# The router's weight on the silu instead of on the product, in a transformer block with routed experts

## The chip, the cores and the metric

The kernel runs on one core of a Trainium2 chip. The core has TensorE (PE, matrix products), VectorE (DVE), ScalarE (ACT), GpSimd (POOL) and SyncE (SP, which here only issues transfers). Each engine works through its own list of instructions in order; semaphores tie the lists together. The metric is device microseconds from the start to the end of the program, as a median of executions.

## The reference

The input is x, 8 batches of 512 tokens with 128 channels, float32. Each batch passes an attention block and a feed-forward block, each with a residual and a layer norm:

```python
x = _layernorm(x + _L0_attn_ref(x, ...), axis=-1)
x = _layernorm(x + _L0_ffn_ref(x, ...), axis=-1)
```

The attention is of the linear kind: q, k and v for 16 heads of 8 channels, k and v each layer-normed per head, a matrix of 8x8 per head from k and v, then two projections with a gelu between. The feed-forward block has one shared expert pair and 64 routed experts of 64 hidden units, of which a router gives six to each token, with weights comb (tokens x experts):

```python
shared = jax.nn.silu(x @ sg_w.T) * (x @ su_w.T) @ sd_w.T
...
h = jax.nn.silu(jnp.einsum('th,eih->eti', x, eg_w)) * jnp.einsum('th,eih->eti', x, eu_w)
routed = jnp.einsum('eti,ehi,te->th', h, ed_w, comb)
```

So a hidden unit is silu(gate) * up * comb, and the three factors may be multiplied in any order.

## The kernel before

Everything stays on chip but the inputs and outputs. Channels or hidden units lie on the 128 partitions and a batch's 512 tokens along the free axis. The experts are taken two at a time, so that a batch is 33 steps: step 0 is the shared pair (no weight), steps 1 to 32 the routed ones. To keep float32 accuracy each product is three matmuls on a high part (`_hi`, a rounding to the matmul's format) and a low part (`_lo`, the rest).

A step runs over five engines. TensorE: gate and up, three matmuls of 512 columns each, into two pairs of PSUM banks that alternate (`gate_up`). ScalarE: `silu` from the gate bank into SBUF (`gate_act`, L583). VectorE: the product of silu and the up bank (`product`, L887). GpSimd: the product times `comb`, the router's weight (`scale`, L800; in the last step of the last batch VectorE does it, `scale_last`). ScalarE: the high part (`hidden_hi`, L592). VectorE: the low part, as hid - hid_hi (`hidden_lo`, L901). TensorE: `down`, three matmuls that add into y_ps, three steps after the step's gate (LAG = 3). In step 32 two downs, of steps 29 and 30, follow each other without a gate between.

The order on each engine is written out. In step k ScalarE does silu(k), then hid_hi(k-1); VectorE does product(k), then hid_lo(k-1); GpSimd does scale(k); TensorE does gate(k), up(k), down(k-3). Up(k) waits until the product two steps before has read its bank.

Between these, tables (`PE_AT`, `ACT_AT`, `POOL_AT`, `DVE_AT`, `KV_ROOTS`, `LN_ROOTS`) put the next batch's attention and the last batch's layer norm. An entry (step, place) says behind which piece of a step the work stands: AHEAD of silu or product, AMID (behind them), or BEHIND hid_hi, hid_lo or down. So the key and value norms stand in steps 5 to 10 (square roots by Newton steps, L938 to L950, tiny VectorE operations), k-transposed-times-v in 13 and 14, the attention's output with `add_x` (L1021), `split_att` (L650) and `rest_att` (L1025) in 16, gelu (L654, which makes ScalarE load another table, and silu load its own again) in 18, the second projection in 21, the layer norms' Newton steps in 22 to 24, norm and transposes in 25 and 26, the norm of the output (L620) in 28, and the router (L1050 to L1117) from 28 to 32. The last batch has no next one and skips the attention.

The silus, hids and products lie in three buffers each (R = 3). The functions that the diff touches, with what calls them:

Of the kernel before, what the change touches and what calls it, by code (L numbers as in the profile page):

```python
# [6 lines left out]
def post_ln_block(  # L7
# [38 lines left out]
    NS = moe_w.shape[2] // P  # L46
# [3 lines left out]
    PIECES = [(0, 0), (1, 0), (0, 1), (1, 1), (0, 2), (2, 0), (2, 1), (2, 2), (1, 2)]  # L50
# [6 lines left out]
    R = 3  # L57
# [4 lines left out]
    with ctx:  # L62
# [12 lines left out]

        work = sb("work", [P, 3 * R, T])
        silu = [work[:, i, :] for i in range(R)]
        prod = [work[:, 2 * R + i, :] for i in range(R)]
        hid = [work[:, R + i, :] for i in range(R)]
        stage = [work[:, 3 * i:3 * i + 3, :].rearrange("p a t -> p (a t)")[:, 0:PC * P]  # L80
                 .rearrange("p (j h) -> p j h", h=P) for i in range(3)]
# [83 lines left out]
        comb = sb("comb", [P, T])  # L165
# [17 lines left out]
        s_whi, s_wlo = sem("weights_hi"), sem("weights_lo")  # L183
# [25 lines left out]
        def wait(eng, which, value):  # L209

            if not (isinstance(value, int) and value <= 0):
                eng.wait_ge(which, value)

        def chunks_done(b, step):

            return b * NS + (step + 1)
# [23 lines left out]
        def scaled_done(b, step):  # L240

            return b * (NS - 1) + step
# [333 lines left out]
        def _(act):  # L576

            def gate_act(b, side, first, step):
                act.wait_ge(s_gate, chunks_done(b, step))
                if first and step == 0:  # L580
                    act.wait_ge(s_wlo, len(PIECES) - 2)
                wait(act, s_prod, chunks_done(b, step - R))
                act.activation(silu[step % R], banks(side, step)[0][:, :], ACT.Silu)\  # L583
                    .then_inc(s_silu, 1)

            def hidden_hi(b, step):
                if step == 0:
                    act.wait_ge(s_prod, chunks_done(b, 0))
                else:
                    act.wait_ge(s_scaled, scaled_done(b, step))  # L590
                wait(act, s_down, chunks_done(b, step - R))
                act.copy(hid_hi[step % R][:, :], hid[step % R]).then_inc(s_hhi, 1)  # L592

# [199 lines left out]
        def _(pool):  # L793
            def scale(b, step):

                pool.wait_ge(s_prod, chunks_done(b, step))  # L796
                if step == 1:
                    pool.wait_ge(s["comb"], b + 1)
                wait(pool, s_hlo, chunks_done(b, step - R))
                pool.tensor_tensor(hid[step % R], prod[step % R], comb[:, :],  # L800
                                   ALU.mult).then_inc(s_scaled, 1)

            def rest(out, whole, hi, done):
# [7 lines left out]
            def batch(b, side, first, last):  # L811
                n = b + 1
                for step in range(NS):

                    if step >= 1 and not (last and step == NS - 1):
                        scale(b, step)
                    here = (step, BEHIND)
                    if not last:
                        if POOL_AT["rest_kn"] == here:
                            rest_kn(n)  # L820
# [50 lines left out]
        def _(dve):  # L871

            def product(b, side, first, step):

                dve.wait_ge(s_silu, chunks_done(b, step))
                dve.wait_ge(s_up, chunks_done(b, step))
                if step == 0:
                    wait(dve, s_hlo, chunks_done(b, -R))
                    if first:
                        dve.wait_ge(s_wlo, len(PIECES) - 1)  # L880
                else:
                    if first and step == 1:
                        dve.wait_ge(s_wlo, len(PIECES))

                    wait(dve, s_scaled, scaled_done(b, step - R) if step > R
                         else scaled_done(b - 1, NS - R + step % R))
                dve.tensor_tensor((hid if step == 0 else prod)[step % R], silu[step % R],  # L887
                                  banks(side, step)[1][:, :], ALU.mult).then_inc(s_prod, 1)

            def scale_last(b, step):  # L890

                dve.wait_ge(s_prod, chunks_done(b, step))
                dve.wait_ge(s["comb"], b + 1)
                dve.wait_ge(s_scaled, scaled_done(b, step - 1))
                wait(dve, s_hlo, chunks_done(b, step - R))
                dve.tensor_tensor(hid[step % R], prod[step % R], comb[:, :],
                                  ALU.mult).then_inc(s_scaled, 1)

            def hidden_lo(b, step):
# [275 lines left out]
            def batch(b, side, first, last):  # L1175
                for step in range(NS):
                    between(b, side, first, last, (step, AHEAD))
                    product(b, side, first, step)
                    if last and step == NS - 1:
                        scale_last(b, step)  # L1180
                    between(b, side, first, last, (step, AMID))
                    if step >= 1:
                        hidden_lo(b, step - 1)
                    elif not first:
                        hidden_lo(b - 1, NS - 1)
                    between(b, side, first, last, (step, BEHIND))
# [171 lines left out]
```

## Time and profile before

| what | value |
|---|---|
| runs, us | 789.51, 800.32, 789.0; median 789.51 |
| profiled execution, us | 790.66 |
| its span, first to last instruction | 788.9 us, 11495 instructions |
| busy: PE, DVE, ACT, POOL | 88%, 83%, 54%, 54% of the span |
| mean granted TensorE clock | 0.976 |
| weighing L800 on GpSimd | 255 times, 377.3 us, 1489 ns each |
| hid_lo L901 on VectorE | 264 times, 261.2 us, 989 ns each |
| product L887 on VectorE | 248 times 681 ns, 16 more from other banks |
| hid_hi L592 and silu L583 on ScalarE | 264 times 622 ns; 248 times 596 ns |

Durations that are named with a start are of the batch between 337 and 428 us. A row of a timeline has its start, its duration, engine, line, operation, what it writes from what it reads with shapes, and, in brackets, how long its engine sat idle before it and who ended that. A row of the waits has who waited for whom. An operation that could not begin because another engine held something is in the trace as a longer duration, not as idle time. All rows name tiles without their number: `work` holds silu, product and hid alike, so the line tells which is meant.

### The profile page before, as it was taken

To read this page: it belongs to the slowest core of one execution; us is meant where nothing else is said; L and a number is where in the kernel's file an instruction comes from. 1 tells how busy PE (TensorE), PEld (TensorE's weight loads), DVE (VectorE), ACT (ScalarE), POOL (GpSimd) and SP (SyncE) were. 2 spreads that over 40 slices of the span, in tenths; PEclk is the share of its full clock that TensorE was granted. 3 is DMA by queue.
4 is the path that set the end of the run, shared out by engine and by line. 5 is a ranking of instruction groups with operands and counts; after the bars stand their busy time and mean duration, and the time that the engine had idled before them with its cause. 6 is when DMAs were issued, how large, how long until landed. Compare 5 with 4: busy or idle time off the path is not lost.

```text
span 788.9 us, 11495 instructions
## 1 busy us (share of the span) xinstructions
PE 697.4 (88%) x3049; PEld 543.3 (69%) x3049; DVE 656.6 (83%) x1268; ACT 428.0 (54%) x867; POOL 422.4 (54%) x287
## 2 busy tenths in 40 slices
PE   7668989898998889898998989968898979989994
PEld 6557767676776667676776767756676757768873
DVE  6887987989888988879878897869978898787675
ACT  4334457554765457554664547534475546645653
POOL 4535556546554565545564465534656455636762
PEclk9987999999999999999999999989999999999999
DMA  5320000000010000000000000000000000000000
GB/s 204 114 73 1 0 15 0 1 1 1 1 28 2 0 2 1 27 2 0 1 0 27 0 0 0 27 5 1 1 1 27 2 0 2 1 15 0 1 4 25
DMA packets 7168, 12.05 MB, mean 15 GB/s; under 512 B 576, under 2 KB 4672, under 8 KB 7104
## 3 DMA queue, kind: packets, MB, share of 16 engines
q1 hardware_dynamic: 6816, 11.04, 4.3%
q8 instruction: 22, 0.36, 0.2%
q10 hardware_dynamic: 288, 0.30, 0.2%
q14 instruction: 42, 0.34, 0.2%
HBM read 9.25 MB, written 2.10 MB: 14 GB/s over the span
## 4 chain that ended last, share of the span: by engine, by line
issue 56%; POOL 22%; PE 10%; DVE 8%; ACT 2%; POOLq 1%; DMA 1%; DVEq 0%; ACTq 0%; SPq 0%
POOL work L800 21%; POOL kn L804 1%; PE y_ps L325 1%; DVE work L887 1%; DMA xt<-x_t_in 1%; POOLq L796 1%; PE y_ps L327 1%; PE y_ps L326 1%; DVE tmp L948 1%; DVE tmp L946 1%; PE a_ps L325 1%; ACT hid_hi L592 1%; PE up_ps L327 1%; PE gate_ps L325 1%; PE gate_ps L326 1%
## 5 line engine op out<-in xcount | busy, mean ns | idle before, releaser
L800 POOL TENSOR_TENSOR work<-work,comb 128x512 f32<-128x512 f32 x255 | 377.3, 1489 | 317.6 <-DVE work L887 293.0
L901 DVE TENSOR_TENSOR hid_lo<-work,hid_hi 128x512 fp32r<-128x512 f32 x264 | 261.2, 989 | 65.8 <-ACT hid_hi L592 64.8
L592 ACT CAST hid_hi<-work 128x512 fp32r<-128x512 f32 x264 | 164.3, 622 | 219.3 <-POOL work L800 213.3
L887 DVE TENSOR_TENSOR work<-work,up_ps 128x512 f32<-128x512 f32 x248 | 168.8, 681 | 21.6 <-ACT work L583 8.1
L583 ACT ACTIVATE work<-gate_ps 128x512 f32<-128x512 f32 x248 | 147.8, 596 | 44.0 <-PE gate_ps L327 43.1
L325 PE MATMUL y_ps<-hid_hi,moe_hi 128*128 128x512 f32 x264 | 111.1, 421 | 46.4 <-ACT hid_hi L592 43.8
L325 PEld LDWEIGHTS y_ps<-hid_hi,moe_hi 128*128 128x128 f32 x264 | 50.0, 189 | 81.2 <-ACT hid_hi L592 64.3
L327 PE MATMUL y_ps<-hid_hi,moe_lo 128*128 128x512 f32 x264 | 105.0, 398 | 0.0
L326 PE MATMUL y_ps<-hid_lo,moe_hi 128*128 128x512 f32 x264 | 104.4, 396 | 0.0
L325 PE MATMUL up_ps<-xn_hi,moe_hi 128*128 128x512 f32 x248 | 100.0, 403 | 4.6 <-DVE work L887 4.3
L325 PE MATMUL gate_ps<-xn_hi,moe_hi 128*128 128x512 f32 x248 | 98.7, 398 | 0.0
L326 PE MATMUL gate_ps<-xn_lo,moe_hi 128*128 128x512 f32 x248 | 97.8, 394 | 0.0
L326 PE MATMUL up_ps<-xn_lo,moe_hi 128*128 128x512 f32 x248 | 97.6, 393 | 0.0
L327 PE MATMUL up_ps<-xn_hi,moe_lo 128*128 128x512 f32 x248 | 97.2, 392 | 0.0
L327 PE MATMUL gate_ps<-xn_hi,moe_lo 128*128 128x512 f32 x248 | 97.1, 391 | 0.0
L325 PEld LDWEIGHTS up_ps<-xn_hi,moe_hi 128*128 128x128 f32 x248 | 46.5, 188 | 24.4 <-DVE work L887 15.1
L327 PEld LDWEIGHTS y_ps<-hid_hi,moe_lo 128*128 128x128 f32 x264 | 50.1, 190 | 11.8
L326 PEld LDWEIGHTS y_ps<-hid_lo,moe_hi 128*128 128x128 f32 x264 | 50.2, 190 | 5.6
L325 PEld LDWEIGHTS gate_ps<-xn_hi,moe_hi 128*128 128x128 f32 x248 | 46.9, 189 | 10.2
L327 PEld LDWEIGHTS gate_ps<-xn_hi,moe_lo 128*128 128x128 f32 x248 | 46.6, 188 | 10.6
L327 PEld LDWEIGHTS up_ps<-xn_hi,moe_lo 128*128 128x128 f32 x248 | 46.6, 188 | 10.6
L326 PEld LDWEIGHTS gate_ps<-xn_lo,moe_hi 128*128 128x128 f32 x248 | 46.8, 189 | 10.2
(179 smaller groups left out, 911.0 us busy)
## 6 DMA issues: line engine op xcount, KB each, us to landing
work<-moe_w_in SPq DMA_DIRECT2D x9, 704.0 KB, 4.1
xt<-x_t_in SPq DMA_DIRECT2D x8, 256.0 KB, 2.7
out<-z_out SPq DMA_DIRECT2D x8, 256.0 KB, 2.3
shared<-proj_in SPq DMA_DIRECT2D x1, 352.0 KB, 3.1
row<-rows_in ACTq DMA_DIRECT2D x1, 288.0 KB, 6.0
col<-cols_in ACTq DMA_DIRECT2D x1, 7.0 KB, 3.3
```

Source lines behind the costliest of these rows:

```text
L325: pe.matmul(out, w_hi, m_hi, start=start, stop=False)
L326: pe.matmul(out, w_hi, m_lo, start=False, stop=False)
L327: return pe.matmul(out, w_lo, m_hi, start=False, stop=stop)
L583: act.activation(silu[step % R], banks(side, step)[0][:, :], ACT.Silu)\
L592: act.copy(hid_hi[step % R][:, :], hid[step % R]).then_inc(s_hhi, 1)
L796: pool.wait_ge(s_prod, chunks_done(b, step))
L800: pool.tensor_tensor(hid[step % R], prod[step % R], comb[:, :], ALU.mult).then_inc(s_scaled, 1)
L804: pool.tensor_tensor(out, whole, hi, ALU.subtract).then_inc(done, 1)
L887: dve.tensor_tensor((hid if step == 0 else prod)[step % R], silu[step % R], banks(side, step)[1][:, :], ALU.mult).then_inc(s_prod, 1)
L901: dve.tensor_tensor(hid_lo[step % R][:, :], hid[step % R], hid_hi[step % R][:, :], ALU.subtract).then_inc(s_hlo, 1)
L946: last = dve.scalar_tensor_tensor(r, y, -0.5, y, ALU.mult, ALU.mult)
L948: last = dve.tensor_tensor(r, r, v, ALU.mult)
```

## The change

GpSimd multiplies the silu by comb, into the buffers that held the product, and VectorE multiplies that by the up bank and writes hid. In step 0, which has no weight, VectorE takes the silu itself, as before. GpSimd's wait for the product becomes a wait for the silu, hid_hi's wait for GpSimd becomes one for the product, and the product waits for GpSimd and for up. The waits that keep a buffer from being overwritten move with them: silu(k) waits for GpSimd's weighing(k-3), the weighing for product(k-3). In the first batch GpSimd also waits for the last piece of weights to be split, which VectorE did before.

```diff
@@ -75,7 +75,7 @@
 
         work = sb("work", [P, 3 * R, T])
         silu = [work[:, i, :] for i in range(R)]
-        prod = [work[:, 2 * R + i, :] for i in range(R)]
+        weighed = [work[:, 2 * R + i, :] for i in range(R)]
         hid = [work[:, R + i, :] for i in range(R)]
         stage = [work[:, 3 * i:3 * i + 3, :].rearrange("p a t -> p (a t)")[:, 0:PC * P]
                  .rearrange("p (j h) -> p j h", h=P) for i in range(3)]
@@ -579,15 +579,17 @@
                 act.wait_ge(s_gate, chunks_done(b, step))
                 if first and step == 0:
                     act.wait_ge(s_wlo, len(PIECES) - 2)
-                wait(act, s_prod, chunks_done(b, step - R))
+                if step == R:
+                    act.wait_ge(s_prod, chunks_done(b, 0))
+                elif step > R:
+                    act.wait_ge(s_scaled, scaled_done(b, step - R))
+                else:
+                    wait(act, s_scaled, scaled_done(b - 1, NS - R + step))
                 act.activation(silu[step % R], banks(side, step)[0][:, :], ACT.Silu)\
                     .then_inc(s_silu, 1)
 
             def hidden_hi(b, step):
-                if step == 0:
-                    act.wait_ge(s_prod, chunks_done(b, 0))
-                else:
-                    act.wait_ge(s_scaled, scaled_done(b, step))
+                act.wait_ge(s_prod, chunks_done(b, step))
                 wait(act, s_down, chunks_done(b, step - R))
                 act.copy(hid_hi[step % R][:, :], hid[step % R]).then_inc(s_hhi, 1)
 
@@ -793,11 +795,11 @@
         def _(pool):
             def scale(b, step):
 
-                pool.wait_ge(s_prod, chunks_done(b, step))
+                pool.wait_ge(s_silu, chunks_done(b, step))
                 if step == 1:
                     pool.wait_ge(s["comb"], b + 1)
-                wait(pool, s_hlo, chunks_done(b, step - R))
-                pool.tensor_tensor(hid[step % R], prod[step % R], comb[:, :],
+                wait(pool, s_prod, chunks_done(b, step - R))
+                pool.tensor_tensor(weighed[step % R], silu[step % R], comb[:, :],
                                    ALU.mult).then_inc(s_scaled, 1)
 
             def rest(out, whole, hi, done):
@@ -812,6 +814,8 @@
                 n = b + 1
                 for step in range(NS):
 
+                    if first and step == 1:
+                        pool.wait_ge(s_wlo, len(PIECES))
                     if step >= 1 and not (last and step == NS - 1):
                         scale(b, step)
                     here = (step, BEHIND)
@@ -872,28 +876,23 @@
 
             def product(b, side, first, step):
 
-                dve.wait_ge(s_silu, chunks_done(b, step))
                 dve.wait_ge(s_up, chunks_done(b, step))
                 if step == 0:
-                    wait(dve, s_hlo, chunks_done(b, -R))
+                    dve.wait_ge(s_silu, chunks_done(b, step))
                     if first:
                         dve.wait_ge(s_wlo, len(PIECES) - 1)
                 else:
-                    if first and step == 1:
-                        dve.wait_ge(s_wlo, len(PIECES))
-
-                    wait(dve, s_scaled, scaled_done(b, step - R) if step > R
-                         else scaled_done(b - 1, NS - R + step % R))
-                dve.tensor_tensor((hid if step == 0 else prod)[step % R], silu[step % R],
+                    dve.wait_ge(s_scaled, scaled_done(b, step))
+                wait(dve, s_hlo, chunks_done(b, step - R))
+                dve.tensor_tensor(hid[step % R], (silu if step == 0 else weighed)[step % R],
                                   banks(side, step)[1][:, :], ALU.mult).then_inc(s_prod, 1)
 
             def scale_last(b, step):
 
-                dve.wait_ge(s_prod, chunks_done(b, step))
-                dve.wait_ge(s["comb"], b + 1)
+                dve.wait_ge(s_silu, chunks_done(b, step))
                 dve.wait_ge(s_scaled, scaled_done(b, step - 1))
-                wait(dve, s_hlo, chunks_done(b, step - R))
-                dve.tensor_tensor(hid[step % R], prod[step % R], comb[:, :],
+                wait(dve, s_prod, chunks_done(b, step - R))
+                dve.tensor_tensor(weighed[step % R], silu[step % R], comb[:, :],
                                   ALU.mult).then_inc(s_scaled, 1)
 
             def hidden_lo(b, step):
@@ -1175,9 +1174,9 @@
             def batch(b, side, first, last):
                 for step in range(NS):
                     between(b, side, first, last, (step, AHEAD))
-                    product(b, side, first, step)
                     if last and step == NS - 1:
                         scale_last(b, step)
+                    product(b, side, first, step)
                     between(b, side, first, last, (step, AMID))
                     if step >= 1:
                         hidden_lo(b, step - 1)
```

The order of the instructions on each engine stays but for the last step of the last batch; what moves is what they wait for. VectorE in steps 15 to 17 of the first batch (L887 is the product, L901 hid_lo, L1021 and L1025 the attention's addition and its low part), before:

```order
L887 TENSOR_TENSOR work<-work,up_ps 128x512 [waits scaled_done,up_ready,silu_done]
L901 TENSOR_TENSOR hid_lo<-work,hid_hi 128x512 [waits hid_hi_done]
L887 TENSOR_TENSOR work<-work,up_ps 128x512 [waits scaled_done,up_ready,silu_done]
L1021 TENSOR_TENSOR shared<-xt,a_ps 128x512 [waits s_attp]
L901 TENSOR_TENSOR hid_lo<-work,hid_hi 128x512 [waits hid_hi_done]
L1025 TENSOR_TENSOR att_lo<-shared,att_hi 128x512 [waits s_atthi]
L887 TENSOR_TENSOR work<-work,up_ps 128x512 [waits scaled_done,up_ready,silu_done]
```

and after the change, with lines that are one less from 900 on:

```order
L887 TENSOR_TENSOR work<-work,up_ps 128x512 [waits hid_lo_done,scaled_done,up_ready]
L900 TENSOR_TENSOR hid_lo<-work,hid_hi 128x512 [waits hid_hi_done]
L887 TENSOR_TENSOR work<-work,up_ps 128x512 [waits hid_lo_done,scaled_done,up_ready]
L1020 TENSOR_TENSOR shared<-xt,a_ps 128x512 [waits s_attp]
L900 TENSOR_TENSOR hid_lo<-work,hid_hi 128x512 [waits hid_hi_done]
L1024 TENSOR_TENSOR att_lo<-shared,att_hi 128x512 [waits s_atthi]
L887 TENSOR_TENSOR work<-work,up_ps 128x512 [waits hid_lo_done,scaled_done,up_ready]
```

The product's wait for `silu_done` (ScalarE) has become one for `scaled_done` (GpSimd); what stands behind it in the list is the same. ScalarE in steps 15 to 19 of that batch (L583 silu, L592 hid_hi, L650 the cast of att, L654 gelu), before:

```order
L583 ACTIVATE work<-gate_ps 128x512 [waits prod_done,gate_ready]
L592 CAST hid_hi<-work 128x512 [waits down_done,scaled_done]
L650 CAST att_hi<-shared 128x512 [waits s_att]
L583 ACTIVATE work<-gate_ps 128x512 [waits prod_done,gate_ready]
L592 CAST hid_hi<-work 128x512 [waits down_done,scaled_done]
L583 ACTIVATE work<-a_ps 128x512 [waits prod_done,gate_ready]
L654 ACT_TABLE_LOAD
L654 ACTIVATE shared<-a_ps,col 128x512 [waits s_p1p]
L592 CAST hid_hi<-work 128x512 [waits down_done,scaled_done]
```

and after:

```order
L588 ACTIVATE work<-gate_ps 128x512 [waits scaled_done,gate_ready]
L594 CAST hid_hi<-work 128x512 [waits down_done,prod_done]
L652 CAST att_hi<-shared 128x512 [waits s_att]
L588 ACTIVATE work<-gate_ps 128x512 [waits scaled_done,gate_ready]
L594 CAST hid_hi<-work 128x512 [waits down_done,prod_done]
L588 ACTIVATE work<-a_ps 128x512 [waits scaled_done,gate_ready]
L656 ACT_TABLE_LOAD
L656 ACTIVATE shared<-a_ps,col 128x512 [waits s_p1p]
L594 CAST hid_hi<-work 128x512 [waits down_done,prod_done]
```

Hid_hi waits for `prod_done` (VectorE) in place of `scaled_done` (GpSimd), and silu the other way round.

## Rows read from the trace of the kernel before

**Rows 1.** Waits: engine, tile, line, releaser; us in total, times, longest us.

```profile
ACT hid_hi L592 <- POOL work L800: 213.3, 145, 2.7
...
PEld y_ps L325 <- ACT hid_hi L592: 64.3, 52, 2.8
...
PEld up_ps L325 <- DVE work L887: 15.1, 38, 1.2
```

**Rows 2.** Single lines: count, duration in ns (shortest/median/longest), first and last start.

```profile
L887 DVE TENSOR_TENSOR work<-work,up_ps x248: 668/680/690, 72.5 to 776.9; 128x512 f32<-128x512 f32 x124
...
L901 DVE TENSOR_TENSOR hid_lo<-work,hid_hi x264: 660/685/1817, 75.1 to 779.0; 128x512 fp32r<-128x512 f32 x132
...
L800 POOL TENSOR_TENSOR work<-work,comb x255: 1262/1313/1817, 73.9 to 775.1; 128x512 f32<-128x512 f32 x128
```

**Rows 3.** Timeline, steps 5 to 13: start us, duration us, instruction, [idle before, releaser].

```profile
351.95 0.60 ACT L583 ACTIVATE work<-gate_ps 128x512 f32<-128x512 f32 x1 [0.40 <-PE gate_ps L327]
...
352.95 0.67 DVE L887 TENSOR_TENSOR work<-work,up_ps 128x512 f32<-128x512 f32 x1
...
357.06 1.30 POOL L800 TENSOR_TENSOR work<-work,comb 128x512 f32<-128x512 f32 x1 [2.07 <-DVE work L887]
...
357.10 1.82 DVE L901 TENSOR_TENSOR hid_lo<-work,hid_hi 128x512 fp32r<-128x512 f32 x1
...
359.07 0.47 PE L325 MATMUL y_ps<-hid_hi,moe_hi 128*128 128x512 f32 x1 [0.27 <-ACT hid_hi L592]
...
377.26 1.11 DVE L901 TENSOR_TENSOR hid_lo<-work,hid_hi 128x512 fp32r<-128x512 f32 x1 [1.23 <-ACT hid_hi L592]
```

**Rows 4.** Timeline, steps 16 to 21.

```profile
383.07 0.64 ACT L583 ACTIVATE work<-gate_ps 128x512 f32<-128x512 f32 x1
...
384.07 0.68 DVE L887 TENSOR_TENSOR work<-work,up_ps 128x512 f32<-128x512 f32 x1
...
385.88 0.62 ACT L650 CAST att_hi<-shared 128x512 fp32r<-128x512 f32 x1
...
392.06 0.60 ACT L583 ACTIVATE work<-gate_ps 128x512 f32<-128x512 f32 x1
...
392.88 0.68 DVE L887 TENSOR_TENSOR work<-work,up_ps 128x512 f32<-128x512 f32 x1
...
393.62 0.50 PE L325 MATMUL up_ps<-xn_hi,moe_hi 128*128 128x512 f32 x1
```

**Rows 5.** Timeline, steps 22 to 26.

```profile
400.08 0.63 ACT L583 ACTIVATE work<-gate_ps 128x512 f32<-128x512 f32 x1
...
401.47 0.17 DVE L946 SCALAR_TENSOR_TENSOR tmp<-rs 128x8 f32<-128x8 f32 x1
...
401.93 0.69 DVE L887 TENSOR_TENSOR work<-work,up_ps 128x512 f32<-128x512 f32 x1
...
402.73 1.29 DVE L946 SCALAR_TENSOR_TENSOR tmp<-rs 128x8 f32<-128x8 f32 x1
...
407.38 0.66 PE L448 MATMUL a_ps<-ident,kv_room 128*128 128x128 f32 x4 [0.28 <-ACT kv_room L673]
```

**Rows 6.** Timeline, steps 26 to 32.

```profile
412.10 0.62 ACT L592 CAST hid_hi<-work 128x512 fp32r<-128x512 f32 x1 [1.55 <-POOL work L800]
...
413.81 0.58 ACT L583 ACTIVATE work<-gate_ps 128x512 f32<-128x512 f32 x1
...
414.50 0.69 DVE L887 TENSOR_TENSOR work<-work,up_ps 128x512 f32<-128x512 f32 x1 [0.48 <-ACT work L583]
...
424.06 1.55 DVE L901 TENSOR_TENSOR hid_lo<-work,hid_hi 128x512 fp32r<-128x512 f32 x1 [0.34 <-ACT hid_hi L592]
...
425.76 0.47 PE L325 MATMUL y_ps<-hid_hi,moe_hi 128*128 128x512 f32 x1 [2.42 <-ACT hid_hi L592]
```

**Rows 7.** Stretches: us, busy of PE, PEld, DVE, ACT, POOL (count), granted clock.

```profile
426.70:430.20 3.50, 3.50 (x10) 2.66 (x10) 3.43 (x11) 1.10 (x2) 0.88 (x1) 0.51 0.00 0
```

## The prediction

> **What bounds the kernel now.** I read the totals first, then the waits, then one batch instruction by instruction. By the totals no engine is full; TensorE and VectorE have the highest busy shares. The waits say how the engines hang together: ScalarE's cast hid_hi waits for GpSimd's weighing (213.3 us in 145 waits, 1.47 each), and TensorE's down matmul waits for hid_hi and for hid_lo behind it (64.3 us in 52 waits, 1.24 each); up waits for the product only 15.1 us [rows 1]. So a step's chain is gate, silu, product, weighing, hid_hi, hid_lo, down, over five engines, and the three steps of lag between gate and down cover it only where no engine is late.
>
> The durations show a second coupling. The product, with one operand in PSUM, takes 668 to 690 ns whatever else runs. hid_lo has both inputs in SBUF and takes 685 ns at the median but up to 1817; the weighing is 1313 at the median and up to 1817 [rows 2]. One pair shows why: hid_lo starts at 357.10, 0.04 behind a weighing of 1.30 us, and takes 1.82, ending 0.56 after the weighing does [rows 3]. The two block each other, and today the weighing starts just when the product ends, which is when hid_lo comes up.
>
> **Where TensorE loses.** I follow the batch from 337 to 428 us; the other middle batches repeat its stalls. They sit at four places: behind the key/value Newton steps, where from the product at 352.95 (step 5) VectorE is the late one until it idles for 1.23 us at 377.26 (step 13) [rows 3]; around the two table loads of gelu, where up(21) at 393.62 starts just as product(19) is done (392.88 + 0.68 = 393.56) [rows 4]; at the layer norm's Newton steps [rows 5]; and at the batch's end, where the second down of step 32 waits 2.42 us [rows 6], behind which the granted clock is 0.51 for 3.5 us, the lower of its two levels [rows 7].
>
> **The change, part by part.** The counts stay: as many weighings, products, casts and subtractions, of the same shapes, and no DMA moves. What changes is the wait in front of each. GpSimd now waits for the silu; VectorE's product waits for GpSimd and up; hid_hi waits for the product alone. A handoff costs about 0.1 (hid_lo ends at 358.92, its matmul starts at 359.07 [rows 3]). Two effects follow, with opposite signs.
>
> *Where VectorE is late*, the weighing is already done when the product runs, and hid_hi follows the product without the 1.30 + 0.1 of GpSimd. *Where TensorE or ScalarE is late*, the product comes 0.1 + 1.30 + 0.1 = 1.5 after the silu's end. VectorE runs in order, so the product's wait holds back everything queued behind it: the previous step's hid_lo, the Newton steps, the attention's additions. Up of two steps later waits for the product as well, as its bank is held that much longer. Step by step:
>
> A, steps 5 to 13. Silu(5) ends at 351.95 + 0.60 = 352.55, so product(5) can start at 354.05 instead of 352.95, 1.1 later; if the weighing finds hid_lo in its way, 1817 - 1313 = 0.5 more. From there VectorE is the limit, and its rate should stay: each weighing still meets one operation with two SBUF inputs. So the late start is handed on to the downs, which already wait here (359.07). The 1.23 that VectorE idles at 377.26 goes, but TensorE has paid by then [rows 3]. I take **+1.3**. Bounds: +2.4, with the 0.5 of blocking at the start and each of five weighings blocking a Newton step for its whole 1.30 where hid_lo is now held 1.82 - 0.68 = 1.14 (1.1 + 0.5 + 0.8); -1.1, if four of them fall beside a product (0.6 saved each) and nothing else is lost.
>
> B, steps 16 to 21. Silu(16) ends at 383.71; product(16) moves from 384.07 to 385.21. The attention's addition stands right behind it (0.68 for the product, 0.68 for itself, 0.1), so the cast of att moves from 385.88 to about 386.5, and with it, in ScalarE's order, silu(17), gelu with its tables and silu(19): 0.6 later. Product(19) then starts at 392.06 + 0.6 + 0.60 + 1.5 = 394.8 instead of 392.88, and up(21) moves by the same 1.9 [rows 4]. If ScalarE keeps its time, it is 392.66 + 1.5 - 392.88 = 1.3. I take **+1.6**; the ends are +1.9 and 0, the latter if one of ScalarE's waits for GpSimd (1.47 each [rows 1]) vanishes just before.
>
> C, steps 22 to 26. Silu(23) ends at 400.71; product(23) goes from 401.93 to 402.2, or with 0.5 of blocking to 402.7. The Newton steps stand behind it, and TensorE's transposes at 407.38 already wait for their end. I take **+0.8**. Today one tiny Newton operation takes 1.29 beside a weighing where its like takes 0.17 [rows 5]: one such blocking (1.1) more gives +1.9, one fewer from the low value of 0.3 gives -0.8.
>
> The Trainium skill (SBUF — State Buffer, "Who interferes with whom") speaks against the change here: a VectorE instruction with two SBUF inputs, or in a two-port mode, and a GpSimd instruction that reads SBUF exclude each other, and the later one waits for the whole of the first. The 1.29 agrees. By that rule a weighing that no longer starts at a fixed place behind the product can stop any Newton step, which is the third rival below.
>
> D, steps 28 to 32. Product(28) waits for silu(28), which ends at 414.39, so by that it would move from 414.50 to 415.9, 1.4 later, with the router's chain behind it. But hid_hi(26), which today waits 1.55 for GpSimd, comes earlier, and the norms and silu(28) with it, by perhaps 1.0: +0.4. Against that stands hid_lo(30), held 1.55 - 0.68 = 0.87 by a weighing: hid_hi(30) comes sooner and that blocking may shift: -0.9 [rows 6]. I take **-0.5**. Bounds: +1.4, and -0.9 - 0.3 (its wait for hid_hi) - 1.7 = -2.9, when the shorter stall keeps the clock up (3.5 us at 0.51 are 1.7 lost [rows 7]).
>
> The last batch carries no next attention stage and has none of these places; its plain steps I cost at nothing, covered by the three steps of lag. If that cover goes, it is one more batch's sum.
>
> **Sum.** 1.3 + 1.6 + 0.8 - 0.5 = +3.2 us per batch, for seven of the eight batches +22.4. The profiled execution took 790.66, so 813; the median shown is 1.15 lower, so **812 us**, 2.8% slower.
>
> **Rivals.** *Faster, the drain wins.* TensorE's waits for hid_hi are 64.3 us; every one of them behind a late VectorE shrinks, as GpSimd is off the path from product to hid_hi. Speaking for it: they are the largest loss of TensorE that the waits show. Against it: VectorE's own order and the blocking are next in line, so that I give it less than half, -27: 763 on the median's basis. It decides if VectorE, not silu, is later at most products; the silu was what the product waited for at 414.50, and product(5) starts 0.4 after silu(5)'s end [rows 3, 6]. *Nothing, the lag covers it.* 52 waits of down are 6 or 7 in a batch of 33 steps: most steps have slack today, and gains and losses at the four places may cancel: 790. Against it: the slack is what the product's 1.5 us is taken from, at every step that TensorE sets. *Slower still, the blocking piles up.* A, B and C at their upper ends and D at zero, 2.4 + 1.9 + 1.9 = 6.2 per batch, +43: 833. That the change does not do what it says is out: every wait stands in the code as told.
>
> **Chances.** Forecast 0.45, drain 0.20, no change 0.20, piling up 0.15. A measurement of this kernel tells about 2% (16 us) from no change: below 774 is faster, above 805 slower. The forecast lies above 805 in 0.40 and within in 0.05; the drain is faster in 0.18, the no-change case within in 0.18 and slower in 0.02, the piling up always slower. So faster 0.18, same 0.25, slower 0.57. The range leaves out the outer parts of the drain and of the piling up: 770 to 838. The forecast's own range is 800 to 825.
>
> **What would show it.** Right: VectorE's product waits for GpSimd in most steps, for over 100 us in all; ScalarE's waits for GpSimd are gone; TensorE's up waits for the product far longer than today's 15.1 us, and its down waits do not fall. Wrong: product waits short, down waits halved and hid_lo's mean well below 989 (then the drain); or all waits moved and the batches still about 90 us apart. A Newton operation of over 1 us in most batches' key/value stretch would be the piling up.

## The result: 14.4 us slower, and where they lie

The changed kernel takes **804.92 us**, the median of 10 runs (803.19 to 809.71); the kernel before took 790.55 in 10 runs beside it. The ratio is 1.0199, with a 95% interval of 1.0175 to 1.0222: a loss of about 2%, clear of noise. The forecast was 812 in a range of 770 to 838; a loss was right, and its size was three fifths of what the sum said (14.4 against 22.4). The profiled execution took 807.75 for a span of 806.0, so its time stands 2.8 above the median; at the kernel before it was 0.1.

The page's busy shares hardly tell the two kernels apart: first the engines' totals, then the weighing and hid_lo (busy us, mean ns, idle before it).

```profile
PE 710.5 (88%) x3049; PEld 536.0 (67%) x3049; DVE 672.2 (83%) x1268; ACT 436.6 (54%) x867; POOL 392.0 (49%) x287
...
L802 POOL TENSOR_TENSOR work<-work,comb 128x512 f32<-128x512 f32 x255 | 349.8, 1374 | 359.4 <-ACT work L588 289.7
L900 DVE TENSOR_TENSOR hid_lo<-work,hid_hi 128x512 fp32r<-128x512 f32 x264 | 252.7, 957 | 3.7 <-ACT hid_hi L594 3.6
```

The waits of the changed kernel (engine, tile, line, releaser; us in total, times, longest) show what moved. L802 is the weighing, L887 the product, L594 hid_hi, L900 hid_lo, L588 silu, L1020 the attention's addition.

```profile
ACT hid_hi L594 <- DVE work L887: 134.6, 136, 2.8
DVE work L887 <- POOL work L802: 75.5, 60, 4.0
...
PEld up_ps L325 <- DVE work L887: 41.9, 45, 1.6
PEld y_ps L325 <- issue: 40.4, 74, 1.7
PEld y_ps L325 <- ACT hid_hi L594: 34.3, 45, 3.0
...
PE y_ps L325 <- DVE hid_lo L900: 27.4, 46, 2.8
...
ACT work L588 <- POOL work L802: 17.7, 36, 1.0
...
PEld a_ps L325 <- DVE shared L1020: 6.4, 7, 1.4
```

Against [rows 1]: ScalarE's wait of 213.3 for GpSimd is gone from hid_hi, and hid_hi waits 134.6 for VectorE instead. TensorE's up waits for the product rose from 15.1 to 41.9. The weight load ahead of down (PEld) waits 34.3 for hid_hi where it waited 64.3, but 40.4 more stand beside it for which the profile names no releaser, and all its idle time hardly moved: 81.2 before, 80.6 now. The row of the matmul itself (PE) names hid_lo, with 27.4; before it was hid_hi, with 43.8:

```profile
PE y_ps L325 <- ACT hid_hi L592: 43.8, 44, 2.4
```

The matmul's idle time fell from 46.4 to 31.1 in all. The product waits for GpSimd in 60 places, and silu, which is on ScalarE, in 36. The row of L1020 is one that the kernel before doesn't have: TensorE waits for the attention's addition, once in each of seven batches.

**A ledger by batch.** I took the batch whose step 0 sits at 156 us in the old trace and 158 in the new one (both at a granted clock of 1.00, and 89.7 and 91.7 us long). In each I read when the first matmul of down(k) starts, counted from down(0), which starts at 165.76 and 167.36:

| up to down of step | before, us | changed, us | later by | the stretch alone | predicted |
|---|---|---|---|---|---|
| 13 (A) | 35.62 | 34.75 | -0.9 | **-0.9** | +1.3 |
| 21 (B) | 55.03 | 56.32 | +1.3 | **+2.2** | +1.6 |
| 26 (C) | 67.97 | 70.82 | +2.9 | **+1.6** | +0.8 |
| 32 (D) | 83.61 | 85.60 | +2.0 | **-0.9** | -0.5 |

This batch is one of those that gain most in A: over the seven, A is 0.0 to -0.9, B +1.1 to +2.2 and C +1.5 to +1.6. Seven batches of +2.0 would be 14, but they are not the whole loss. From one down(0) to the next the seven are +1.1, +2.0, +5.7, +1.9, +0.5, +1.9 and +1.5 longer, 14.6 together; the last batch is 2.0 longer too, and the first down(0) comes 0.5 later. These add up to the 17.1 us between the two profiled spans (788.9 and 806.0); the medians are 14.4 apart. Single batches in both kernels are 4 to 6 us longer than the rest (96.3 in the kernel before, 97.3 and 95.7 in the changed one); in each of them the granted clock is at 0.50, its lower level, for a piece (6.8 us from 518.9 before, beside that of [rows 7]; 6.8 us from 343.2 and 3.4 us from 537.8 now). How much of their length that makes is not shown, and the ledger leaves them out.

**B, the addition.** A piece of the timeline of the changed kernel, step 16 (start, duration, engine, what; in brackets the idle time and who ended it):

```profile
202.18 0.65 ACT L588 ACTIVATE work<-gate_ps 128x512 f32<-128x512 f32 x1
...
202.90 1.66 POOL L802 TENSOR_TENSOR work<-work,comb 128x512 f32<-128x512 f32 x1 [0.82 <-ACT work L588]
...
204.59 0.69 DVE L887 TENSOR_TENSOR work<-work,up_ps 128x512 f32<-128x512 f32 x1 [1.19 <-POOL work L802]
...
205.20 0.68 DVE L1020 TENSOR_TENSOR shared<-xt,a_ps 128x512 f32<-128x512 f32 x1
...
205.93 0.50 PE L325 MATMUL a_ps<-xn_hi,moe_hi 128*128 128x512 f32 x1 [0.88 <-DVE shared L1020]
```

and the same place in the kernel before:

```profile
202.36 0.68 DVE L887 TENSOR_TENSOR work<-work,up_ps 128x512 f32<-128x512 f32 x1
202.96 0.67 DVE L1021 TENSOR_TENSOR shared<-xt,a_ps 128x512 f32<-128x512 f32 x1
...
204.22 0.39 PE L325 MATMUL a_ps<-xn_hi,moe_hi 128*128 128x512 f32 x1
```

The product now waits 1.19 for a weighing that is itself held to 1.66. The addition behind it in VectorE's list reads the attention's output out of the spare banks, into which TensorE wants to put gate(18). Before, the banks were free 0.6 us ahead of time; now TensorE stands for 0.88. In step 21 up(21) waits for the bank that product(19) holds:

```profile
213.87 0.69 DVE L887 TENSOR_TENSOR work<-work,up_ps 128x512 f32<-128x512 f32 x1 [1.39 <-POOL work L802]
...
214.61 0.50 PE L325 MATMUL up_ps<-xn_hi,moe_hi 128*128 128x512 f32 x1 [0.55 <-DVE work L887]
```

**C, the layer norm's Newton steps** (L941 to L949, 8 columns each), changed kernel, steps 23 to 26:

```profile
221.93 1.31 POOL L802 TENSOR_TENSOR work<-work,comb 128x512 f32<-128x512 f32 x1 [1.31 <-ACT work L588]
221.99 1.27 DVE L941 TENSOR_SCALAR rs<-var 128x8 int32<-128x8 int32 x1
...
223.94 1.30 POOL L802 TENSOR_TENSOR work<-work,comb 128x512 f32<-128x512 f32 x1 [0.70 <-ACT work L588]
224.36 0.89 DVE L949 SCALAR_TENSOR_TENSOR rs<-tmp,rs 128x8 f32<-128x8 f32 x1
...
226.17 1.19 DVE L949 SCALAR_TENSOR_TENSOR rs<-tmp,rs 128x8 f32<-128x8 f32 x1
...
227.85 0.69 DVE L887 TENSOR_TENSOR work<-work,up_ps 128x512 f32<-128x512 f32 x1
...
228.59 0.51 PE L325 MATMUL up_ps<-xn_hi,moe_hi 128*128 128x512 f32 x1 [0.76 <-DVE work L887]
```

Three tiny operations that take some 0.17 us undisturbed take 1.27, 0.89 and 1.19, each until the weighing beside it ends (221.93 + 1.31 = 223.24, 221.99 + 1.27 = 223.26). Before there was one of that kind [rows 5]. They stand ahead of product(24), and up(26) waits for its bank.

**A, the key and value norms.** The windows from the start of product(5) to the start of product(15), before (us, then the busy time of PE, PEld, DVE, ACT and POOL, the granted clock, DMA):

```profile
171.32:201.16 29.84, 25.47 (x113) 19.02 (x111) 28.23 (x46) 13.76 (x32) 16.59 (x11) 1.00 0.00 1
```

and changed:

```profile
173.60:202.11 28.51, 25.50 (x111) 18.52 (x109) 27.09 (x44) 13.80 (x32) 15.74 (x11) 1.00 0.00 1
```

VectorE does the same work in 27.09 us of busy time instead of 28.23. In either timeline of this stretch ten of its operations are held by a weighing. Before, six of the ten lose 1.1 each, four of these hid_los of 1.79 to 1.80 against 0.68; together the ten take 8.9 us more than undisturbed. Now five of the ten are tiny operations of 128 columns, and together they take 7.9 more. The Newton operation that multiplies rs by itself shows the shift (count; busy, mean ns), before:

```profile
L946 DVE SCALAR_TENSOR_TENSOR tmp<-rs 128x128 f32<-128x128 f32 x24 | 6.9, 288 | 0.6
```

and changed:

```profile
L945 DVE SCALAR_TENSOR_TENSOR tmp<-rs 128x128 f32<-128x128 f32 x24 | 21.4, 892 | 0.6
```

**The last batch** has no attention and no key or value norms. Counted from its down(0), down(13) comes at 28.36 instead of 27.34, down(21) at 45.77 instead of 43.87, down(26) at 58.15 instead of 55.44 and down(32) at 68.97 instead of 67.01. Hid_lo up to down(13), before and changed (count; busy, mean ns; idle before):

```profile
L901 DVE TENSOR_TENSOR hid_lo<-work,hid_hi 128x512 fp32r<-128x512 f32 x13 | 11.5, 883 | 5.9 <-ACT hid_hi L592 5.9
L900 DVE TENSOR_TENSOR hid_lo<-work,hid_hi 128x512 fp32r<-128x512 f32 x13 | 18.9, 1456 | 0.0
```

In these plain steps the weighing of the changed order lies beside nearly every hid_lo. With the product's 677 ns VectorE then has 2.13 us to do in a step (1.57 before), and a step takes 28.36 / 13 = 2.18 instead of 2.10.

### The profile page after: what moved, and what is told of

Same layout as the page of the kernel before. It is cut to its first block and busy times, and to the rows that moved or that the text cites. A ratio compares the mean times of both kernels' runs of the same rounds, so it can differ in the third digit from the quotient of the medians.

```text
span 806.0 us, 11302 instructions
## 1 busy us (share of the span) xinstructions
PE 710.5 (88%) x3049; PEld 536.0 (67%) x3049; DVE 672.2 (83%) x1268; ACT 436.6 (54%) x867; POOL 392.0 (49%) x287
## 5 line engine op out<-in xcount | busy, mean ns | idle before, releaser
L802 POOL TENSOR_TENSOR work<-work,comb 128x512 f32<-128x512 f32 x255 | 349.8, 1374 | 359.4 <-ACT work L588 289.7
L900 DVE TENSOR_TENSOR hid_lo<-work,hid_hi 128x512 fp32r<-128x512 f32 x264 | 252.7, 957 | 3.7 <-ACT hid_hi L594 3.6
L887 DVE TENSOR_TENSOR work<-work,up_ps 128x512 f32<-128x512 f32 x248 | 168.9, 681 | 92.8 <-POOL work L802 75.5
L594 ACT CAST hid_hi<-work 128x512 fp32r<-128x512 f32 x264 | 164.9, 624 | 140.7 <-DVE work L887 134.6
L588 ACT ACTIVATE work<-gate_ps 128x512 f32<-128x512 f32 x248 | 148.8, 600 | 84.1 <-PE gate_ps L327 65.5
L325 PE MATMUL y_ps<-hid_hi,moe_hi 128*128 128x512 f32 x264 | 114.9, 435 | 31.1 <-DVE hid_lo L900 27.4
L325 PE MATMUL up_ps<-xn_hi,moe_hi 128*128 128x512 f32 x248 | 102.1, 412 | 24.2 <-DVE work L887 24.2
L325 PEld LDWEIGHTS y_ps<-hid_hi,moe_hi 128*128 128x128 f32 x264 | 49.7, 188 | 80.6 <-issue 40.4
L327 PE MATMUL gate_ps<-xn_hi,moe_lo 128*128 128x512 f32 x248 | 97.3, 392 | 0.0
L327 PE MATMUL up_ps<-xn_hi,moe_lo 128*128 128x512 f32 x248 | 97.3, 392 | 0.0
L325 PEld LDWEIGHTS up_ps<-xn_hi,moe_hi 128*128 128x128 f32 x248 | 46.7, 188 | 51.3 <-DVE work L887 41.9
```

Of the source, the lines that this page charges most:

```text
L325: pe.matmul(out, w_hi, m_hi, start=start, stop=False)
L327: return pe.matmul(out, w_lo, m_hi, start=False, stop=stop)
L802: pool.tensor_tensor(weighed[step % R], silu[step % R], comb[:, :], ALU.mult).then_inc(s_scaled, 1)
L887: dve.tensor_tensor(hid[step % R], (silu if step == 0 else weighed)[step % R], banks(side, step)[1][:, :], ALU.mult).then_inc(s_prod, 1)
L900: dve.tensor_tensor(hid_lo[step % R][:, :], hid[step % R], hid_hi[step % R][:, :], ALU.subtract).then_inc(s_hlo, 1)
```

## The experiments

**1. Is it the blocking or the order?** Two readings of the loss were open: the product's wait for GpSimd, which the order makes (the prediction's), or weighings that start at new places and hold VectorE (its third rival). Each order was run with a GpSimd operation of a quarter of the columns, and with one that takes as long but reads almost nothing.

In the order before the product then writes hid itself, and GpSimd writes a buffer that nobody reads; the short one:

```diff
-                pool.tensor_tensor(hid[step % R], prod[step % R], comb[:, :],
+                pool.tensor_tensor(prod[step % R][:, 0:P], hid[step % R][:, 0:P], comb[:, 0:P],
                                    ALU.mult).then_inc(s_scaled, 1)
...
-                dve.tensor_tensor((hid if step == 0 else prod)[step % R], silu[step % R],
+                dve.tensor_tensor(hid[step % R], silu[step % R],
```

the other one, which I call memset:

```diff
-                pool.tensor_tensor(hid[step % R], prod[step % R], comb[:, :],
-                                   ALU.mult).then_inc(s_scaled, 1)
+                pool.tensor_tensor(prod[step % R][:, 0:8], hid[step % R][:, 0:8], comb[:, 0:8],
+                                   ALU.mult)
+                pool.memset(scratch[:, :], 0.0).then_inc(s_scaled, 1)
```

In the changed order GpSimd reads the silu in the same way, still ahead of the product, which waits for it and reads the silu too; so silu waits for the product three steps before, and not for GpSimd. All four leave the router's weight out of the result.

Short, in the order before:

> The order before, with GpSimd weighing 128 of the 512 columns into a buffer that nobody reads (hid goes on unweighed; the waits are the same). GpSimd's operation falls from 1.3 to about 0.4 us. Theory 'path and port': down's waits (64 us) lose most of their cause, hid_lo falls from 989 to 700-800 ns: 735 to 760 us. Rival 'handoffs' (what costs is the chain of semaphores, not GpSimd's time): above 775 us.

Short, in the changed order:

> The changed order, GpSimd weighing 128 of 512 columns likewise and the product reading the silu itself, so that the weight is left out. Theory 'path and port': both the product's wait for GpSimd (75 us) and the blocking shrink, and the two orders come within 6 us of each other: 735 to 765 us. Rival 'handoffs': the changed order stays 10 to 18 us above the other short kernel.

Memset, in the order before:

> The order before, with GpSimd's weighing replaced by an operation on 8 columns and a memset of a scratch buffer, about 1.2 us together, which reads nothing from SBUF (no weighing of hid). Theory: the blocking of hid_lo goes (its mean falls to about 690 ns from 989), the wait for GpSimd stays: 760 to 780 us. Rival 'the port does not matter': 785 to 792 us.

Memset, in the changed order:

> The changed order with the same memset in place of the weighing. Theory 'order': the product still waits 1.3 us behind every silu that is late, so this stays 8 us or more above the memset kernel in the order before: 775 to 795 us. Rival 'blocking' (the change loses because a weighing now stops Newton operations at any place): within 4 us of it, 760 to 780 us.

Measured, with the kernel before at 790.86: short 706.59 (ratio 0.8934, 0.8897 to 0.8971) and 713.69 (0.9034, 0.8994 to 0.9073); memset 720.30 (0.9101, 0.9068 to 0.9134) and 735.99 (0.9297, 0.9262 to 0.9331). All four are far below what I expected, and the 7.1 us between the short two fall between their two theories (within 6, or 10 to 18); the short operation takes 679 and 544 ns, not 0.4 us. Two things follow. The changed order is slower in both pairs, by 7.1 and by 15.7 us, the latter about as much as the change itself, though hid_lo is hardly held there. Groups of instructions in the memset kernel of the order before (line, form, count; busy, mean ns; idle before):

```profile
L804 POOL MEMSET scratch<- 128x1340 f32 x255 | 310.8, 1219 | 0.0
L903 DVE TENSOR_TENSOR hid_lo<-work,hid_hi 128x512 fp32r<-128x512 f32 x264 | 184.1, 697 | 79.4 <-ACT hid_hi L593 76.8
```

and in the changed order, where the product waits 115.7 us for GpSimd:

```profile
L898 DVE TENSOR_TENSOR hid_lo<-work,hid_hi 128x512 fp32r<-128x512 f32 x264 | 182.5, 691 | 1.5 <-ACT hid_hi L590 0.9
L885 DVE TENSOR_TENSOR work<-work,up_ps 128x512 f32<-128x512 f32 x248 | 170.3, 687 | 154.9 <-POOL scratch L801 115.7 <-issue 24.9 <-PE up_ps L328 11.6
```

Hid_lo takes 697 and 691 ns, where the full kernels have 989 and 957. So the order alone suffices for a loss of this size, but with other parts than in the full kernel. By a ledger like the one above, A costs 0.4 to 1.2 and B 1.1 to 1.5 in the seven batches; C costs nothing (within 0.1) in six of them and 0.6 in one, where a Newton operation is held for 1.35; and down(26) of the last batch comes 0.02 later. So C's loss, and the last batch's up to there, need the holds; a loss in B doesn't. And the blocking as such costs both orders some 70 us: in the memset pair GpSimd takes at least as long on the path (370 + 1219 ns against 1489, 281 + 1217 against 1374), and the two are 790.86 - 720.30 = 70.6 and 804.92 - 735.99 = 68.9 us faster than their full kernels.

**2. Stretch by stretch.** A list in the changed kernel says which steps weigh the silu; the others weigh the product as before, with the waits of each form.

```diff
+    AHEAD_STEPS = range(1, 14)      # also range(14, 28), range(28, 33), and (1 to 13, 28 to 32)
...
             def scale(b, step):
-                pool.wait_ge(s_silu, chunks_done(b, step))
+                ahead = step in AHEAD_STEPS
+                pool.wait_ge(s_silu if ahead else s_prod, chunks_done(b, step))
```

Steps 1 to 13:

> Steps 1 to 13 of each batch weigh the silu (as the change does), steps 14 to 32 weigh the product (as before). Ledger theory, from the lateness of the down products in the two traces: stretch A alone gained 0.9 us a batch, so about 784 us (780 to 788). Rival, the phase theory: what a stretch gains or loses depends on where the steps ahead of it left the engines, the terms don't add, and the gain is swallowed at the first full stop, so 787 to 794, no different from before. The prediction on record, term A +1.3 a batch: about 800.

Steps 14 to 27:

> Steps 14 to 27 weigh the silu, the rest the product. Ledger theory: stretches B and C lost 2.2 and 1.6 us a batch, +3.8 x 7, so about 817 us (811 to 823), slower than the whole change. Phase theory: B and C lose so much only because A runs the engines into them early; from the lag of before they lose half or less, 795 to 808. The prediction on record, +2.4 a batch: about 807.

Steps 28 to 32:

> Steps 28 to 32 alone weigh the silu. Ledger theory: D gained 0.85 us a batch, so about 785 us (781 to 788). Phase theory: D's gain in the changed kernel is lateness that the batch's end takes back anyway, so 788 to 796, no different from before.

Steps 1 to 13 and 28 to 32:

> Steps 1 to 13 and 28 to 32 weigh the silu, steps 14 to 27 the product. Ledger theory: -1.75 us a batch, so about 778 us (773 to 784), faster than both kernels. Phase theory: the sum of the two kernels with one stretch each at best, 785 to 794.

Measured against 791.31 of before: steps 1 to 13, 785.86 (0.9942, 0.9915 to 0.9969); 14 to 27, 810.62 (1.0248, 1.0200 to 1.0297); 28 to 32, 794.77 (1.0055, 1.0017 to 1.0094); 1 to 13 with 28 to 32, 786.41 (0.9948, 0.9919 to 0.9977). The first two side with the ledger: stretch A is a gain, and B and C are the loss, though with +19.3 instead of +26, just below the range of that theory. The term on record, +1.3 for A, is refuted. (In the last batch of the kernel with steps 1 to 13 these lose 0.9 all the same.) The last two contradict the ledger for D, where the phase theory was right: alone, steps 28 to 32 lose (down(32) is 0.8 late in the ledger's batch). The traces suggest why. With D in the old form, down(26) at +3.9 becomes down(32) at +2.9 (steps 14 to 27), and -1.1 becomes -0.4 (steps 1 to 13): the waits at the batch's end [rows 6] absorb some of a late arrival and give back some of an early one. The ledger's -0.9 at D is that, not a gain of D's own.

**3. Single products.** If the loss lies in what is queued behind a waiting product, three steps of B and C should carry it: 16 (the addition), 19 (up(21)) and 23 (the Newton steps). The rival was a loss spread over all fourteen. Against the kernel with steps 14 to 27:

```diff
-    AHEAD_STEPS = range(14, 28)
+    AHEAD_STEPS = (16,)             # also (16, 19, 23), all but these three, and range(6, 14)
```

Step 16 alone:

> The order of before, but step 16 alone weighs the silu. Theory of the queue (the loss is what stands in VectorE's order behind a product that waits for GpSimd: behind product(16) the attention's addition, for which the spare pair of banks of chunk 18 waits): TensorE's first matmul into that pair waits about 1.0 us a batch, so +7, about 798 us (795 to 801). Rival, the theory of the whole stretch (each step loses a little; no single product matters, and the slack of the other thirteen absorbs it): 789 to 793.

Steps 16, 19 and 23:

> The order of before, but steps 16, 19 and 23 weigh the silu. Theory of the queue: step 16 costs 1.0 us a batch (the addition), 19 costs 0.7 (up(21) waits for its bank), 23 costs 0.9 or more (the layer norm's Newton steps stand behind product(23), product(24) behind them, and up(26) waits for its bank): 2.6 x 7 = +18, about 809 us (804 to 812), nearly all that steps 14 to 27 cost (810.6). Theory of the whole stretch: 3 of 14 steps, a fifth to a third of the loss, 794 to 798.

All steps but these three:

> The changed order in all steps but 16, 19 and 23, which weigh the product. Theory of the queue: the 2.6 us a batch go, 804.9 - 18 = about 787 us (783 to 792), as fast as the kernel with steps 1 to 13 alone. Theory of the whole stretch: three steps bring back a fifth to a third, 799 to 802. A mixture would be a loss that moves on to the next product in front of a queue (22, 24, 28): 793 to 798.

Steps 6 to 13:

> Steps 6 to 13 alone weigh the silu. Theory: stretch A has two parts, a late start of 0.67 us at product(5), which waits for silu(5) and GpSimd, and a faster VectorE behind it (28.5 instead of 29.8 us from product(5) to product(13), as hid_lo is no longer held by the weighing in steps 5 to 7). Without the first part the gain grows to 1.2 to 1.6 us a batch: 780 us (777 to 783). Rival: the weighing's place beside hid_lo in steps 6 to 8 is itself a matter of the phase that steps 1 to 5 set, and the gain shrinks: 785 to 791.

Measured against 792.25 of before: step 16 alone, 812.11 (1.0229, 1.0164 to 1.0295); the three, 811.83 (1.0207, 1.0134 to 1.0281); all but the three, 802.12 (1.0118, 1.0046 to 1.0190); steps 6 to 13, 785.61 (0.9901, 0.9863 to 0.9940).

A loss spread evenly is out: one weighing of 33 in a batch, moved ahead of its product, costs as much as fourteen. But it costs nearly three times what I expected, and the timeline of that kernel shows what I had overlooked (L813 is the weighing, L904 product(16), L1049 the addition):

```profile
204.35 2.92 POOL L813 TENSOR_TENSOR work<-work,comb 128x512 f32<-128x512 f32 x2 [1.22 <-DVE work L909]
...
207.30 0.69 DVE L904 TENSOR_TENSOR work<-work,up_ps 128x512 f32<-128x512 f32 x1 [2.43 <-POOL work L813]
207.90 0.68 DVE L1049 TENSOR_TENSOR shared<-xt,a_ps 128x512 f32<-128x512 f32 x1
...
208.64 0.50 PE L337 MATMUL a_ps<-xn_hi,moe_hi 128*128 128x512 f32 x1 [1.78 <-DVE shared L1049]
```

Where a step of the old form is followed by one of the new, GpSimd does two weighings on end, that of product(15) and that of silu(16), and product(16) waits for both: 2.43 instead of 1.19. Such a seam is an artefact of mixing. It makes the price of the place larger, and the chain the same: product, addition, bank, TensorE. The last batch of the same kernel has no addition, and product(16) doesn't find the two weighings on end. It waits 1.25 for GpSimd, about what it waits in the changed kernel (1.19), and down(21) still comes at 43.87 behind down(0), just as before:

```profile
764.12 0.69 DVE L904 TENSOR_TENSOR work<-work,up_ps 128x512 f32<-128x512 f32 x1 [1.25 <-POOL work L813]
```

So it is not the product's wait that costs there, but what is queued behind it. That the three steps together cost no more than step 16 alone suggests that the later waits fit into the lateness that 16 has made.

All but the three came out where the spread loss was expected (799 to 802), yet not for its reason. In that trace no wait of gate(18) for the addition is left, down(21) starts 0.03 later than before, not 1.3, and then the seam at step 23 loses it again. GpSimd (L813), a Newton operation (L978), product(24) and up(26):

```profile
221.75 4.29 POOL L813 TENSOR_TENSOR work<-work,comb 128x512 f32<-128x512 f32 x3 [2.68 <-DVE work L909]
...
224.86 1.20 DVE L978 SCALAR_TENSOR_TENSOR rs<-tmp,rs 128x8 f32<-128x8 f32 x1
...
226.55 0.69 DVE L904 TENSOR_TENSOR work<-work,up_ps 128x512 f32<-128x512 f32 x1
...
227.29 0.50 PE L337 MATMUL up_ps<-xn_hi,moe_hi 128*128 128x512 f32 x1 [1.87 <-DVE work L904]
```

So steps 16 and 19 are shown to be where B loses 1.3 of its 2.2; where the other 0.9 lie stays open. For 23 the run decides nothing, as the seam puts 1.87 in place of 0.76; what C costs without weighings that hold its Newton steps the memset pair shows: nothing in six batches of seven.

Steps 6 to 13 were to drop the late start of product(5). They only moved it: the seam is now at step 6, with three weighings on end and an up that waits for product(6).

```profile
170.80 4.34 POOL L813 TENSOR_TENSOR work<-work,comb 128x512 f32<-128x512 f32 x3 [1.82 <-DVE work L909]
...
175.21 0.68 DVE L904 TENSOR_TENSOR work<-work,up_ps 128x512 f32<-128x512 f32 x1
...
175.94 0.50 PE L337 MATMUL up_ps<-xn_hi,moe_hi 128*128 128x512 f32 x1 [1.58 <-DVE work L904]
```

At down(13) it is 0.5 ahead, steps 1 to 13 are 0.9 ahead. (The two figures of VectorE's rate in that expectation, 28.5 and 29.8, run to product(15), as in the windows above, not to product(13).) With a ratio of 0.9901 it is the fastest of the kernels that keep the whole computation, 1% below the kernel before and, by the two ratios, 3% below the changed one; the interval of steps 1 to 13 overlaps with its own.

## Why the prediction was right, and where its steps were not

- **A, +1.3, measured -0.9** (0.0 to -0.9 over the seven batches)**.** This step failed. "From there VectorE is the limit, and its rate should stay": it became 1.3 us faster up to product(15), because the ten holds cost 7.9 instead of 8.9 and 0.2 of idle time went. The late start was there, 0.7 instead of 1.1 (counted from down(0) like the ledger), and was made up for. In the memset pair, with few holds to shrink, A does cost 0.4 to 1.2. The lower bound of -1.1 had the right cause, holds that shrink; I had taken it for an end of the range.
- **B, +1.6, measured +2.2.** (The text's own terms put att's cast at 385.21 + 0.68 + 0.68 + 0.1 = 386.67, 0.8 later, not at 386.5.) The chain over the addition, att's cast and product(19) went as told; product(19) lost 2.0 between down(13) and its own start, for 1.9 in the text. What was missing is a customer of the addition: I followed its result to ScalarE, and not the bank that it frees to TensorE, which now waits 0.88 for it. Part of the 2.2, 0.9, has no place yet.
- **C, +0.8, measured +1.6.** The Newton steps were the place. Three of them were held, where I allowed for one more than today's one as the upper end, +1.9. Here the rule of the Trainium skill (SBUF — State Buffer, "Who interferes with whom") speaks true: the three rows above end with the weighing beside them. The same section of the Trainium skill states that a GpSimd instruction which only writes SBUF doesn't contend with a VectorE instruction that has two SBUF inputs. The memset kernels agree: hid_lo at 697 and 691 ns.
- **D, -0.5, measured -0.9,** but not for the reason given: alone the steps lose, and what looks like a gain is the end of the batch that takes up lateness.
- **The last batch at nothing, measured +2.0.** This step failed as well. "Covered by the three steps of lag" was the reason given, and the lag does cover the product's wait: in the memset pair down(26) is 0.02 late (down(32) 0.9), in the changed kernel 2.7. What it doesn't cover is a VectorE that the weighings hold in nearly every step (hid_lo 1456 ns instead of 883 up to down(13)). This is the blocking of the third rival, in the batch where I had seen none.
- **The signs.** Up waiting for the product (41.9) and hid_lo's mean not well below 989 (957) came as told. Hid_hi no longer waits for GpSimd, but ScalarE's waits for it are not gone: silu has 17.7. The product waits for GpSimd in 60 steps of 248 and for 75.5 us, neither in most steps nor for over 100. Down's waits I had read off the row of its weight load, 64.3, which names hid_hi alone. That row halved, which I had named as a sign of the drain, while all idle time of the load stayed (80.6) and that of the matmul fell by a third (31.1): the row mostly shows who ends the wait. That the drain is what A gained by is not shown; the memset kernel of the changed order, where hid_hi follows the product in the same way, loses in A. Newton operations of over 1 us in the key/value stretch, named as the sign of the blocking that piles up, came too, in the stretch that gained: they replaced holds on hid_lo. A sign that counts holds on one kind of operation only is no measure of holds in all.
- **Order or blocking.** Both. The sum's main cause, the product that waits behind a silu, is borne out by the memset pair (+15.7) and by step 16, where something is queued behind that product. C and the last batch are the blocking.
- **The total** is right in part by luck: in the ledger's batch A came out 2.2 below its term, B and C together 1.4 above theirs, and the last batch adds 2.0 that were not in the sum.

## What to carry to other kernels

When a wait is moved onto an instruction in the middle of an in-order list, go down the list behind it and ask of each entry not only who reads its result but whose buffer it frees. Here moving an operation from behind an instruction to a place ahead of it paid where that instruction was late for another reason: in steps 1 to 13 of the batches with key and value norms (up to -0.9), not in those of the last batch (+1.0) and not in 14 to 27. A kernel may use both forms, at the price of a seam where they meet. And a ledger of starts, stretch by stretch and from one anchor, shows a gain and a loss that the total of 2% hides; it has to take in every batch, the plain one too.

## What the runs showed of the hardware

How much the holds between GpSimd and VectorE are worth I had not expected: with GpSimd busy as long on the path and reading eight columns instead of 512, the old order falls from 790.86 to 720.30, by 9%, and hid_lo's longest from 1817 [rows 2] to 1024 ns:

```profile
L903 DVE TENSOR_TENSOR hid_lo<-work,hid_hi x264: 658/692/1024, 75.2 to 710.2; 128x512 fp32r<-128x512 f32 x132
```

That is nearly five times the effect of the change. Of the tiny operations one of 8 columns can take seven times as long (1.27 against 0.17 us in stretch C). Some are held beside the memset too, though it reads nothing; this one, in the memset kernel of the changed order, has a single input and ends with the memset (292.21 + 1.35 = 293.56, 292.32 + 1.22 = 293.54):

```profile
292.21 1.35 DVE L939 TENSOR_SCALAR rs<-var 128x8 int32<-128x8 int32 x1
292.32 1.22 POOL L801 MEMSET scratch<- 128x1340 f32 x1
```

No run here shows a form that still computes the weight and keeps this gain.
